# A mask row spread by TensorE, coordinates first in the transfers, and new orders, in an attention and graph kernel

## The edit

The mask was read from memory 128 times over, one copy per partition, by the first transfer of SyncE. Now ScalarE's queue reads one row of 256 numbers, VectorE compares it with zero (`mr`), TensorE multiplies it by a column of ones into PSUM (`mb`), and VectorE reads the spread mask there. `LOADS` begins with the coordinates of batch 0 (`xyz0`), and their distances stand among the first products. The warm-up products are 5 in place of 14. All five lists of steps are new orders of the same steps, with `mb` and `mr` added. Core of the diff (the lists are cut to their first lines):

```diff
-WARM_UP = 14
+WARM_UP = 5
...
-LOADS = "mask ctxT x0 xyz0 loraB wk xyz1 x1 small wq wv wo"
+LOADS = "xyz0 ctxT x0 loraB wk xyz1 x1 small wq wv wo"
...
 PE_STEPS = """
-lora0:0 dist0_0:1 router0:0 dist0_1:2 dist0_2:3 dist0_3:4 keys:6,7 adjT0:2,3 mixed0:0,1 dist1_0:4 lora1:5 dist1_1:4
-ua0:0,2 router1:1 ub0 values:4,5 uc0 mixed1:3,0 dist1_2:1 qa0:2,4 dist1_3:5 ua1:3,6 qb0 ub1 qc0 lora2:5 sc0_0:0,1
...
+mb:0 dist0_0:1 lora0:2 dist0_1:3 dist0_2:4 router0:2 dist0_3:5 keys:6,7 lora1:3 values:0,1 mixed0:2,3 adjT0:4,5
+router1:0 dist1_0:1 ua0:2,6 dist1_1:1 ub0 dist1_2:0 mixed1:1,3 uc0 dist1_3:2 ua1:1,7 qa0:3,6 ub1 qb0 uc1 sc0_0:0,1
...
 ACT_STEPS = """
-sq0 low0 lbh rE0 wqh sq1 adjC0 mh0_0 mh0_1 woh low1 rE1 sq2 kh kb0 xh0_0 vb0 mh1_0 mh1_1 xh0_1 xb0_0 xb0_1 qh0_0
...
+sq0 lbh low0 sq1 wqh rE0 kh low1 woh sq2 mh0_0 mh0_1 adjC0 rE1 mh1_0 mh1_1 xh0_0 xb0_0 kb0 xh0_1 xb0_1 qh0_0 qf0_0
...
 DVE_STEPS = """
-fa init a_ready fm rA0 near0_2 near0_0 near0_3 near0_1 rB0 near1_0 ml0_0 ml0_1 near1_1 rA1 rB1 raw0_0 nan0_0 kl vr
...
+mr fa a_ready fm near0_2 near0_3 near0_1 near0_0 rA0 rB0 mk kl vr ml0_0 ml0_1 rA1 near1_0 rB1 near1_1 raw0_0 nan0_0
...
 SP_STEPS = """
-ld_xyz2 kst ks0 ld_x2 qsh0 qs0 ld_x3 sd0 ks1 qsh1 sd1 qs1 ld_fs ld_xyz3 qsh2 ks2 qs2 sd2 ks3 qsh3 qs3 sd3
+ld_xyz2 kst ks0 ld_x2 qsh0 ld_x3 qs0 sd0 qsh1 ks1 qs1 sd1 ld_xyz3 ld_fs qsh2 ks2 qs2 sd2 qsh3 ks3 sd3 qs3
...
-                elif name == "mask":
-                    src = mask.rearrange("b v -> (b v)").unsqueeze(0).broadcast_to([P, B * V])
-                    load(mask_all_i[:], src, "mask_all")
...
+                elif kind == "mb":
+                    pe.wait_ge(ones_ready, 1)
+                    pe.wait_ge(mask_row_ready, 1)
+                    mm(bank("mb", b)[:, 0:B * V], ones_row[:], mask_row[:], True, True).then_inc(mask_spread, 1)
...
+            act.dma_start(mask_row_i[:], mask.rearrange("b v -> (b v)").unsqueeze(0)).then_inc(loads["mask_all"], 16)
...
+                elif kind == "mr":
+                    loaded(dve, "mask_all")
+                    dve.tensor_scalar(mask_row[:], mask_row_i[:], 0.0, None, ALU.not_equal).then_inc(mask_row_ready, 1)
                 elif kind == "fa":
-                    loaded(dve, "mask_all")
-                    link(dve.tensor_scalar(attended[:], mask_all_i[:], 0.0, None, ALU.not_equal))
-                    link(dve.tensor_scalar(left_out[:], mask_all_i[:], 0.0, None, ALU.is_equal))
-                    link(dve.tensor_reduce(count[:], attended[:].rearrange("p (b v) -> p b v", b=B), AX_X, ALU.add))
+                    attended = bank("mb", 0)[:, 0:B * V]
+                    dve.wait_ge(mask_spread, 1)
+                    link(dve.tensor_scalar(left_out[:], attended, 0.0, None, ALU.is_equal))
+                    link(dve.tensor_reduce(count[:], attended.rearrange("p (b v) -> p b v", b=B), AX_X, ALU.add))
                     link(dve.reciprocal(per_count[:], count[:]))
```

More of the change, by code:

```diff
@@ L38 @@
 BANK = 512
-WARM_UP = 14
+WARM_UP = 5
 POOL_LN = ()
-LOADS = "mask ctxT x0 xyz0 loraB wk xyz1 x1 small wq wv wo"
+LOADS = "xyz0 ctxT x0 loraB wk xyz1 x1 small wq wv wo"
 PE_STEPS = """
-lora0:0 dist0_0:1 router0:0 dist0_1:2 dist0_2:3 dist0_3:4 keys:6,7 adjT0:2,3 mixed0:0,1 dist1_0:4 lora1:5 dist1_1:4
-ua0:0,2 router1:1 ub0 values:4,5 uc0 mixed1:3,0 dist1_2:1 qa0:2,4 dist1_3:5 ua1:3,6 qb0 ub1 qc0 lora2:5 sc0_0:0,1
-uc1 router2:7 sc0_1:2,3 rows0:0,1 sc0_2:4,5 sc0_3:2,3 qa1:6,4 adjT1:2,3 shift0:5 dist2_0:7 qb1 mixed2:2,3 qc1
@@ L51 @@
[L51 to L70, removed]
@@ L71 @@
-wa2_6:0,3,1 wc0_6 wb2_6 wd0_6 wc2_6 ga0_6:1,4 wd2_6 gb0_6 ga2_6:2,5 gc0_6 gb2_6 gd0_6 gc2_6 wa3_7:3,0,0 gd2_6 wb3_7
-wa0_7:1,2,1 wc3_7 wb0_7 wd3_7 wc0_7 ga3_7:3,4 wd0_7 gb3_7 ga0_7:0,5 gc3_7 gb0_7 gd3_7 gc0_7 wa2_7:1,2,0 gd0_7 wb2_7
-wa1_7:0,3,1 wc2_7 wb1_7 wd2_7 wc1_7 ga2_7:1,4 wd1_7 gb2_7 ga1_7:2,5 gc2_7 gb1_7 gd2_7 gc1_7 gd1_7
+mb:0 dist0_0:1 lora0:2 dist0_1:3 dist0_2:4 router0:2 dist0_3:5 keys:6,7 lora1:3 values:0,1 mixed0:2,3 adjT0:4,5
+router1:0 dist1_0:1 ua0:2,6 dist1_1:1 ub0 dist1_2:0 mixed1:1,3 uc0 dist1_3:2 ua1:1,7 qa0:3,6 ub1 qb0 uc1 sc0_0:0,1
@@ new lines @@
+qc0 lora2:7 sc0_1:0,1 adjT1:2,3 sc0_2:4,5 rows0:0,1 sc0_3:6,7 router2:2 dist2_0:3 qa1:6,7 shift0:3 lora3:4
+mixed2:2,5 qb1 router3:3 qc1 sc1_0:4,5 ua2:2,6 w0_0:4,5 ub2 w0_1:4,5 uc2 sc1_1:2,3 at0_0:4,5,7 at0_1 w0_2:2,3
+dist2_1:6 w0_3:2,3 at0_2 sc1_2:2,3 at0_3 dist2_2:6 sc1_3:2,3 dist2_3:4 qa2:5,7 shift1:4 norm0:2,3 qb2 mixed3:4,6 qc2
+oa0 w1_0:2,3 sc2_0:4,5 w1_1:6,7 ob0 sc2_1:2,3 oc0 sc2_2:4,5 at1_0:2,3,6 ua3:0,7 w1_2:4,5 ub3 sc2_3:4,5 uc3 at1_1
+shift2:0 w1_3:4,5 at1_2 at1_3 qa3:1,7 rows1:4,5 qb3 wa0_0:2,3,0 qc3 norm1:0,1 wb0_0 sc3_0:6,7 wc0_0 sc3_1:0,1 wd0_0
@@ new lines @@
+oa1 sc3_2:2,3 w2_0:0,1 ob1 w2_1:2,3 oc1 at2_0:0,1,4 ga0_0:2,3 w2_2:6,7 gb0_0 at2_1 gc0_0 w2_3:6,7 at2_2 gd0_0
+sc3_3:6,7 wa1_0:2,5,1 at2_3 wa0_1:6,7,0 wb1_0 shift3:3 norm2:0,1 wc1_0 rows2:3,4 wd1_0 wb0_1 oa2 wc0_1 ob2 wd0_1
+ga0_1:2,5 w3_0:0,1 gb0_1 w3_1:6,7 gc0_1 oc2 gd0_1 at3_0:0,1,2 wa0_2:3,6,0 w3_2:4,5 at3_1 wb0_2 w3_3:4,5 at3_2 wc0_2
+wd0_2 at3_3 ga0_2:7,4 ga1_0:3,5 gb0_2 gb1_0 gc0_2 norm3:0,1 gc1_0 rows3:2,6 gd1_0 gd0_2 wa2_0:3,7,1 adjT2:0,1 wb2_0
+oa3 wa1_1:4,5,0 ob3 wc2_0 oc3 wd2_0 wb1_1 dist3_0:3 wc1_1 dist3_1:2 wd1_1 dist3_2:6 ga2_0:3,0 dist3_3:1 gb2_0
@@ new lines @@
+ga1_1:2,7 gc2_0 gb1_1 gd2_0 adjT3:4,5 gc1_1 wa0_3:1,3,1 gd1_1 wb0_3 wa3_0:0,6,0 wc0_3 wb3_0 wd0_3 ga0_3:2,7 wc3_0
+gb0_3 wd3_0 gc0_3 ga3_0:1,3 gd0_3 gb3_0 wa1_2:0,6,1 gc3_0 wb1_2 gd3_0 wc1_2 wa2_1:1,2,0 wd1_2 ga1_2:7,4 wb2_1 gb1_2
+wc2_1 gc1_2 wd2_1 gd1_2 ga2_1:3,5 wa0_4:0,1,1 gb2_1 wb0_4 gc2_1 wc0_4 gd2_1 wd0_4 ga0_4:4,2 wa3_1:3,6,0 gb0_4 wb3_1
+gc0_4 wc3_1 gd0_4 wd3_1 wa2_2:7,0,1 ga3_1:1,4 wb2_2 gb3_1 wc2_2 gc3_1 wd2_2 gd3_1 ga2_2:5,2 wa0_5:1,3,0 gb2_2 wb0_5
+gc2_2 wc0_5 gd2_2 wd0_5 ga0_5:0,4 wa3_2:5,6,1 gb0_5 wb3_2 gc0_5 wc3_2 gd0_5 wd3_2 wa2_3:7,0,0 ga3_2:1,2 wb2_3 gb3_2
@@ new lines @@
+wc2_3 gc3_2 wd2_3 ga2_3:3,6 gd3_2 gb2_3 wa0_6:7,0,1 gc2_3 wb0_6 gd2_3 wc0_6 wa3_3:1,2,0 wd0_6 wb3_3 ga0_6:3,6 wc3_3
+gb0_6 wd3_3 ga3_3:0,7 gc0_6 gb3_3 gd0_6 gc3_3 wa2_4:1,2,1 gd3_3 wb2_4 wa1_3:0,3,0 wc2_4 wb1_3 wd2_4 ga2_4:4,5 wc1_3
+gb2_4 wd1_3 gc2_4 ga1_3:2,0 gd2_4 gb1_3 wa3_4:1,3,1 gc1_3 wb3_4 gd1_3 wc3_4 wa2_5:2,4,0 wd3_4 ga3_4:0,5 wb2_5 gb3_4
+wc2_5 gc3_4 wd2_5 gd3_4 ga2_5:1,2 wa1_4:0,3,1 gb2_5 wb1_4 gc2_5 wc1_4 gd2_5 wd1_4 wa3_5:1,4,0 ga1_4:5,6 wb3_5 gb1_4
+wc3_5 gc1_4 wd3_5 ga3_5:0,7 gd1_4 gb3_5 wa2_6:1,2,1 gc3_5 wb2_6 gd3_5 wc2_6 wa1_5:0,3,0 wd2_6 wb1_5 ga2_6:4,5 wc1_5
@@ L74 @@
+gb2_6 wd1_5 gc2_6 ga1_5:2,0 gd2_6 gb1_5 wa3_6:1,3,1 gc1_5 wb3_6 gd1_5 wc3_6 wa0_7:2,4,0 wd3_6 ga3_6:0,5 wb0_7 gb3_6
+wc0_7 gc3_6 wd0_7 gd3_6 ga0_7:1,2 wa1_6:0,3,1 gb0_7 wb1_6 gc0_7 wc1_6 gd0_7 wd1_6 wa3_7:1,4,0 ga1_6:0,5 wb3_7 gb1_6
+wc3_7 gc1_6 wd3_7 ga3_7:2,3 gd1_6 gb3_7 wa2_7:4,0,1 gc3_7 wb2_7 gd3_7 wc2_7 wa1_7:1,2,0 wd2_7 wb1_7 ga2_7:3,4 wc1_7
+gb2_7 wd1_7 ga1_7:0,5 gc2_7 gb1_7 gd2_7 gc1_7 gd1_7
 """
 ACT_STEPS = """
-sq0 low0 lbh rE0 wqh sq1 adjC0 mh0_0 mh0_1 woh low1 rE1 sq2 kh kb0 xh0_0 vb0 mh1_0 mh1_1 xh0_1 xb0_0 xb0_1 qh0_0
@@ L77 @@
[L77 to L86, removed]
@@ L87 @@
-uh3_12 uh3_13 ph2_12 ph2_13 ph3_14 uh0_12 ph3_15 uh0_13 uh2_12 uh2_13 ph0_14 ph0_15 ph2_14 uh3_14 ph2_15 uh3_15
-uh0_14 uh0_15 uh2_14 uh2_15 uh1_14 uh1_15
+sq0 lbh low0 sq1 wqh rE0 kh low1 woh sq2 mh0_0 mh0_1 adjC0 rE1 mh1_0 mh1_1 xh0_0 xb0_0 kb0 xh0_1 xb0_1 qh0_0 qf0_0
+qh0_1 qf0_1 low2 xb1_0 xh1_0 adjC1 kb1 xb1_1 rE2 xh1_1 vb0 sh0 low3 mh2_0 mh2_1 qh1_0 qf1_0 rE3 qh1_1 qf1_1 ex0_0
+ex0_1 xb2_0 xh2_0 ex0_2 ex0_3 xh2_1 xb2_1 ac0_0 vb1 ac0_1 kb2 sh1 ah0_0 qh2_0 ah0_1 qf2_0 mh3_0 qh2_1 mh3_1 qf2_1
@@ new lines @@
+sq3 ex1_0 ex1_1 dev0 ex1_2 kb3 ex1_3 xh3_0 xh3_1 fh ac1_0 ph0_0 ac1_1 ph0_1 vb2 sh2 qh3_0 qf3_0 qh3_1 qf3_1 ah1_0
+ah1_1 uh0_0 uh0_1 ex2_0 ex2_1 dev1 ex2_2 ex2_3 ph1_0 ph0_2 ph1_1 ac2_0 vb3 ac2_1 sh3 ph0_3 ah2_0 ah2_1 uh1_1 uh1_0
+uh0_2 uh0_3 ex3_0 ex3_1 ph0_4 dev2 ph0_5 ex3_2 ex3_3 uh0_4 uh0_5 xb3_1 xb3_0 ac3_0 ph2_0 ph2_1 ac3_1 ph0_6 ah3_0
+ah3_1 ph1_2 ph1_3 ph0_7 uh2_0 adjC2 uh2_1 dev3 uh1_2 uh1_3 adjC3 ph3_0 ph3_1 uh0_6 ph1_4 uh0_7 ph1_5 uh3_0 uh3_1
+ph2_2 ph2_3 ph0_9 ph0_8 uh1_4 ph3_2 uh1_5 ph3_3 uh2_2 uh2_3 ph1_6 ph1_7 uh0_8 uh0_9 ph2_4 ph2_5 uh3_2 uh3_3 ph0_10
@@ new lines @@
+ph0_11 uh2_4 uh2_5 ph3_4 ph3_5 uh0_10 uh0_11 ph2_6 ph2_7 uh3_4 uh3_5 ph0_12 ph0_13 uh2_6 uh2_7 ph3_6 ph3_7 ph2_8
+uh0_12 uh0_13 ph2_9 uh3_6 uh3_7 ph0_14 ph0_15 ph3_8 uh2_8 ph3_9 uh2_9 uh1_6 uh1_7 ph2_10 ph2_11 ph1_8 uh3_8 uh3_9
+ph1_9 uh2_10 uh2_11 ph3_10 ph3_11 uh1_8 uh1_9 ph2_12 ph2_13 uh3_10 uh3_11 ph1_10 ph1_11 ph3_12 uh2_12 uh2_13 ph3_13
+uh1_10 uh1_11 ph2_14 ph2_15 ph1_12 uh3_12 uh3_13 ph1_13 uh0_14 uh0_15 ph3_14 ph3_15 uh1_12 uh1_13 uh3_14 uh3_15
+ph1_14 ph1_15 uh2_14 uh2_15 uh1_14 uh1_15
@@ L89 @@
 """
 DVE_STEPS = """
-fa init a_ready fm rA0 near0_2 near0_0 near0_3 near0_1 rB0 near1_0 ml0_0 ml0_1 near1_1 rA1 rB1 raw0_0 nan0_0 kl vr
[L92 to L109, removed]
+mr fa a_ready fm near0_2 near0_3 near0_1 near0_0 rA0 rB0 mk kl vr ml0_0 ml0_1 rA1 near1_0 rB1 near1_1 raw0_0 nan0_0
```

(21 more changed lines are left out.)

20 lines of the change are left out of this document (15 added, 5 removed).

## The program it belongs to

```python
# L0: low-rank update, weighted by a router
w = softmax(x @ router_W.T + router_b)
a_sum = einsum('bsh,arh->bsr', x, lora_A)          # lora_A is the context (4 x 64 x 512)
x = nan_to_num(x + SCALING * einsum('bsn,bsnh->bsh', w, einsum('bsr,nhr->bsnh', a_sum, lora_B)))
# L1: cross attention, 32 heads of 16, keys and values from the context
Q = x @ Wq.T + bq; K = ctx @ Wk.T + bk; V = ctx @ Wv.T + bv
scores = where(mask != 0, Q K.T / 4, -inf)          # mask: 4 x 64 int32
x = layernorm(x + (softmax(scores) @ V) @ Wo.T + bo) * ln_g + ln_b
# L2 and L3: four blocks each, the same neighbours in all
d2 = sq[:, :, None] + sq[:, None, :] - 2 * einsum('bdn,bdm->bnm', ctx, ctx)   # 512 x 512 per batch
idx = top_k(-d2, 8)
for i in range(4):
    p = where(x >= 0, x, 0.01 * x)
    x = (fside[i] @ p + sum over the 8 neighbours of fside[i] @ p) / 9 + x
```

## The kernel as it stood

| What | Value |
|---|---|
| time, median of 3 runs (lowest, highest) | 391.87 us (391.63, 392.79) |
| the profiled execution: its time, its span | 391.98 us, 390.2 us |
| TensorE matmul busy | 372.0 us, 95% |
| VectorE, ScalarE, GpSimd busy | 279.2, 181.1, 127.6 us |
| chain that ended last, TensorE's share | 80% |
| DMA moved in the second and third fortieth of the span (9.8 to 29.3 us) | 299 and 380 GB/s |
| wv: issue to landing | 11.6 us |
| mask columns: issue to landing | 6.4 us |
| TensorE waits for the softmax's exponentials, in all | 4.4 us, 6 times |

### One profiled run, no edit

One profiled execution on the slowest core, in us unless ns is written; L12 is line 12 of the kernel. 1 busy time (PEld: TensorE's weight loads), 2 busy tenths in 40 slices (PEclk: granted clock), 3 DMA queues, 4 the chain that ended last, 5 costly groups with the idle time before them and its releaser, 6 DMA issues.

```text
span 390.2 us, 6603 instructions
## 1 busy us (share of the span) xinstructions
PE 372.0 (95%) x2428; PEld 311.5 (80%) x2428; DVE 279.2 (72%) x418; ACT 181.1 (46%) x308; POOL 127.6 (33%) x120
## 2 busy tenths in 40 slices
...
GB/s 176 299 380 77 127 38 149 61 2 125 86 110 125 113 2 114 89 7 2 2 2 2 0 0 2 0 2 2 0 3 0 2 0 0 3 2 0 2 108 108
DMA packets 25198, 22.60 MB, mean 58 GB/s; under 512 B 9552, under 2 KB 20688, under 8 KB 25168
## 3 DMA queue, kind: packets, MB, share of 16 engines
...
...
## 4 chain that ended last, share of the span: by engine, by line
PE 80%; DMA 6%; DVE 4%; SPq 4%; ACT 3%; issue 2%; POOL 0%; ACTq 0%; DVEq 0%; POOLq 0%
PE slot L561 78%; DMA wk<-in_WkT 3%; SPq L493 2%; ACT probT L966 2%; DMA fs_raw<-in_fsideT 1%; DVE shift L1240 1%; DMA q_stack<-shiftT 1%; SPq L522 1%; SPq L442 1%; PE slot L684 1%; PE slot L675 1%; ACT L966 1%; DVE x L1223 1%; DVE x L1225 0%; PE slot L716 0%
## 5 line engine op out<-in xcount | busy, mean ns | idle before, releaser
L1055 POOL TENSOR_TENSOR p_lo<-p_full,p_hi 128x512 fp32r<-128x512 f32 x64 | 87.1, 1371 | 128.9 <-ACT p_hi L1006 128.8
L1006 ACT ACTIVATE p_hi<-p_full 128x512 fp32r<-128x512 f32 x64 | 39.9, 630 | 73.0 <-DVE p_full L1302 73.0
L561 PE MATMUL slot<-adj,u_hi 128*128 128x512 f32 x256 | 69.2, 395 | 0.0
L561 PE MATMUL slot<-adj,u_lo 128*128 128x512 f32 x256 | 68.5, 394 | 0.0
L1307 DVE TENSOR_TENSOR u_lo<-slot,u_hi 128x512 fp32r<-128x512 f32 x64 | 42.9, 686 | 34.5 <-ACT u_hi L1016 33.9
L1302 DVE SCALAR_TENSOR_TENSOR p_full<-points 128x512 f32<-128x512 f32 x64 | 63.1, 1003 | 3.3
L561 PE MATMUL slot<-fs_hi,p_hi 128*128 128x256 f32 x256 | 63.8, 283 | 0.5 <-ACT probT L966 0.5
L561 PE MATMUL slot<-fs_lo,p_hi 128*128 128x256 f32 x256 | 63.7, 282 | 0.0
L1312 DVE SCALAR_TENSOR_TENSOR points<-slot,points 128x512 f32<-128x512 f32 x64 | 43.5, 687 | 23.5 <-PE slot L561 23.3
L1016 ACT ACTIVATE u_hi<-slot 128x512 fp32r<-128x512 f32 x64 | 37.4, 597 | 44.2 <-PE slot L561 43.7
L561 PEld LDWEIGHTS slot<-adj,u_lo 128*128 128x128 f32 x256 | 45.9, 189 | 9.1 <-issue 1.3
...
## 6 DMA issues: line engine op xcount, KB each, us to landing
...
wv<-in_WvT SPq DMA_DIRECT2D x1, 1024.0 KB, 11.6
```

Source lines behind the costliest of these rows:

```text
L561: return pe.matmul(dst, lhsT, rhs, start=start, stop=stop, skip_group_check=True)
L1006: act.activation(p_hi[b][:, (i % 2) * H:(i % 2 + 1) * H], p_full[:, p_buf[b, i]], ACT.Copy)\
L1055: pool.tensor_tensor(lo[:, cut], full[:, cut], hi[:, cut].bitcast(F32), ALU.subtract)\
```

## Expected

The prediction took the kernel as bound by transfers where the change acts on data, the keys starting when wk lands. It summed 391.87 - 0.5 (wk's landing) - 1.3 (new order) = 390.1 us, range 387.3 to 392.6 us.

## Timing with the edit

The edit saved 1.3% of the run time.

| | before | after |
|---|---|---|
| time, median of 6 runs each (lowest, highest) | 392.13 us (391.63, 392.79) | 387.34 us (386.67, 388.07) |
| ratio, 95% interval | | 0.9872 (0.9858 to 0.9886) |
| span of the profiled execution | 390.2 us | 386.3 us |

What follows compares the result with a forecast made beforehand.

Steps and rivals of the forecast that it cites:

- 0.5 us off the landing of wk: At the kernel's head: without the mask's transfer on SyncE's queue, wk lands sooner; 0.46 us issue and some 0.4 us transfer, partly overlapping.
- Nine fewer warm-up products end in time in which TensorE waits anyway: At the kernel's head: cutting the warm-up products only shortens work in time TensorE spends waiting; no gain was credited.
- Earlier distances do not start the keys by themselves: Ahead of the keys product: it starts when wk lands, 17.46 us, so earlier distances and a cheaper mask alone gain nothing.
- The new order: Behind the keys: earlier distance passes and batch 0 graph steps among later attention recover a quarter of 5.2 us, 1.3 us.
- The ways to a slower kernel: Strongest opposite case: a microsecond each for two new waits and no gain behind, 393.4 us; slower by over 0.3%, chance 0.17.
- three new heads of line: Lora B's cast ahead of the router's copy; values product right behind the keys, needing wv; VectorE waiting for mask columns.

## Looking back

### Why the prediction was wrong

The prediction gave 390.1 us, in 387.3 to 392.6; measured were 387.34, at the very edge of that, and a gain of 4.8 us against 1.8. Direction and place were right, the size at the head of the kernel was not.

**The main cause, by the runs.** The keys product, TensorE's first large block of work, ends 2.35 us sooner, at 22.28 us in place of 24.63, because its weights, wk, landed at 14.8 in place of 17.4 us and TensorE had by then nearly finished what stands ahead of it. 1.5 us more come behind it in the profiles, from the new order of the steps. Of the head, four things are needed at once, and each undone alone put the keys' end back by 1.6 us or more: the coordinates first in the transfers (25.41 us without, since TensorE's first distance product then waits for them until 10.7 us), the mask row in place of the 128 copies (25.94, of which 1.8 us are a fall of the clock in the keys), the 5 warm-up products in place of 14 (23.89), and the new lists of steps (23.99 with those of before). That it is the distance product ahead of the low-rank one that counts in the lists is argued from the timeline and not shown: it was not moved alone.

**"0.5 us off the landing of wk" was the step that failed.** It was the price of one issue, 0.46 us, and of 128 KB at full rate, for the mask's transfer that goes. Measured were 2.6 us. Even for the mask alone the price was too low: with the coordinates back in their old place and the mask row kept, wk landed at 16.1 us, 1.3 us sooner than before. And the term left out the other half of the change: where the coordinates stand in the transfers. That alone, in the kernel before, brought wk 0.6 us sooner (16.8); both together give more than the sum. The kernel before moves about 200 GB/s from 7.5 to 10.5 us while they run between x and lora B, and 320 to 390 around it. With the coordinates back there in the changed kernel the stretch returned (124 to 238 GB/s from 5.5 to 9 us) and wk landed at 16.1 us. With the coordinates of batch 1 moved behind x of batch 1, the later low stretch moved with them, from 13.5 to 15.0 us, and wk landed at 14.2. The page "SBUF — State Buffer" of the Trainium skill, section "Door 1: The DMA port swizzle", says that partitions 0 to 63 reach 8 of the 16 ports, and gives 196 GB/s measured for them against 328 for all 128. The traces agree: about 200 GB/s while tiles of 64 partitions are in the stream. The moves show that the low rate goes with these tiles; that it is their 64 partitions is the page's account, as no run changed that number. In the 3 us some 600 KB were moved, so other packets share the stretch with the 256 KB of coordinates.

**The mask's copies cost far more than their bytes.** With them put back alone, wk landed at 17.0 us against 14.8. By the sizes of SyncE's packets in the trace, 3,328 KB, as much as all transfers up to wk hold, had been moved by about 13.4 us in the changed kernel, when wk still lacked 1.4 us: by its landing 340 KB more had been moved, so later transfers had overtaken it. With the copies, 3,456 KB were reached at about 13.9 us, and wk came 3.1 us later, after 600 KB more. So most of the delay is in the tail of wk, which shares the DMA engines with what follows. Why the copies stretch that tail was not tested; it stays open.

**"Nine fewer warm-up products end in time in which TensorE waits anyway" was wrong.** In the kernel before they may. But the change itself puts a product, the mask's, behind them, and VectorE's work behind that. With 14 warm-ups in the changed kernel the low-rank product began at 10.63 us in place of 8.75 and the keys 1.6 us later; by the medians the kernel took 0.35% more, with intervals that overlap. The step also left out what the warm-ups did for the clock: with 14 in the kernel before it rose at 5.0 us, with 5 in the changed kernel at 12.7, and the low-rank product ran at half speed. 14 in the changed kernel did not save it, as the clock had fallen again by 10.6 us.

**"Earlier distances do not start the keys by themselves"** held for the kernel before, where wk was last. Once wk lands at 14.6 us it fails: with the lists of before in the changed kernel TensorE was at its distance products until 16.5 us. The low-rank product takes 3.69 us at the lower clock, against 1.95 before, so the head of TensorE's list becomes as long as the wait for wk.

**The new order, forecast at 1.3 us, came near in size, and partly by luck.** Span less keys' end was 365.6 to 366.0 us in the three kernels with old lists and 363.5 to 364.7 in the five with new ones; changed kernel against kernel before, 1.5 us. The forecast took a quarter of TensorE's 5.2 us of waits in two stretches (56 to 72 and 120 to 150 us). Half of them went, 2.5 us, but from 90 to 120 us its waits grew by 1.8 us, which the forecast had not seen. By the medians, 4.8 us less the 2.35 of the head, about 2.4 us come behind the keys; this is an estimate, as the head of the other runs is not known. The changed kernel waits less for the softmax's exponentials (2.5 us in 4 waits, against 4.4 in 6).

**The ways to a slower kernel did not come.** They were three new heads of line, of which the forecast let two cost a microsecond each. The cast of lora B (11.60 to 13.51 us) does hold the copy for the router, but by a microsecond in which TensorE has a distance product. wv landed at 23.1 us (12.21 + 10.9), before the values product at 23.84. VectorE took the mask columns at 24.55 us, right behind its work for the router and without a wait.
